# Embedding by units of time, separate places for the first two units, and a new order of work in a Mamba-style tower on one core

**Profile.** One profiled execution on the slowest core, in us unless ns is written; L12 is line 12 of the kernel. 1 busy time (PEld: TensorE's weight loads), 2 busy tenths in 40 slices (PEclk: granted clock), 3 DMA queues, 4 the chain that ended last, 5 costly groups with the idle time before them and its releaser, 6 DMA issues.

```text
span 858.9 us, 13009 instructions
## 1 busy us (share of the span) xinstructions
PE 737.6 (86%) x3887; PEld 338.4 (39%) x3887; DVE 709.2 (83%) x1158; ACT 536.8 (62%) x985; POOL 569.1 (66%) x732
## 2 busy tenths in 40 slices
PE   7676768999998999989999999899899898898782
PEld 4444413334334344353343343433533434223361
DVE  5477718989989889889799898898897988987687
ACT  0374585867868877777677778677777876113231
POOL 0274883885987968868869778599688785312233
PEclk9985769999999999999999999999999999899996
DMA  8100593883965847848739468668395594686011
GB/s 289 56 26 13 121 222 95 198 222 82 222 178 130 210 107 176 216 122 207 210 82 216 114 163 217 169 145 228 94 211 142 118 234 119 139 225 148 7 38 56
DMA packets 59785, 128.06 MB, mean 149 GB/s; under 512 B 9812, under 2 KB 15236, under 8 KB 59204
## 3 DMA queue, kind: packets, MB, share of 16 engines
q1 hardware_dynamic: 59716, 127.23, 58.8%
HBM read 74.48 MB, written 52.72 MB: 148 GB/s over the span
## 4 chain that ended last, share of the span: by engine, by line
PE 27%; POOL 26%; DVE 21%; ACT 10%; issue 8%; SPq 5%; DMA 2%; POOLq 0%; DVEq 0%; ACTq 0%
POOL pads L633 13%; POOL xi L633 4%; POOL late L648 4%; DVE late L1331 4%; PE dense_ps L911 3%; PE readout L949 3%; PE decay L963 3%; PE dense_ps L1007 3%; ACT prods L766 2%; SPq L519 2%; PE sums L988 2%; PE dense_ps L901 2%; DVE xs L1242 2%; PE dense_ps L927 2%; ACT pads L758 1%
## 5 line engine op out<-in xcount | busy, mean ns | idle before, releaser
L766 ACT ACTIVATE prods<-pads,par_sb 128x384 f32<-128x384 f32 x276 | 156.6, 608 | 25.0 <-POOL xi L633 16.6
L901 PE MATMUL dense_ps<-xT,win_sb 128*128 128x384 f32 x384 | 151.2, 521 | 20.2 <-ACT gate_sb L739 10.5
L633 POOL TENSOR_TENSOR pads<-pads,prods 128x384 f32<-128x384 f32 x138 | 149.4, 1083 | 28.6 <-ACT prods L766 15.5
L633 POOL TENSOR_TENSOR xi<-xi,prods 128x384 f32<-128x384 f32 x138 | 138.1, 1011 | 13.9 <-ACT prods L766 0.5
L1335 DVE TENSOR_TENSOR late<-inject,late 128x1024 f32<-128x1024 f32 x88 | 107.8, 1225 | 9.2
L974 PE MATMUL inject<-late,lu 28*64 28x512 f32 x768 | 111.0, 649 | 1.6 <-DVE late L1335 0.5
L1331 DVE SCALAR_TENSOR_TENSOR late<-decay,late 128x1024 f32<-128x1024 f32 x88 | 106.8, 1214 | 5.0 <-PE decay L963 4.6
L901 PEld LDWEIGHTS dense_ps<-xT,win_sb 128*128 128x128 f32 x384 | 67.7, 194 | 102.7 <-DVE xs L1289 23.7
L949 PE MATMUL readout<-late,lq 128*48 128x512 f32 x384 | 106.5, 630 | 0.8 <-DVE late L1321 0.7
L963 PE MATMUL decay<-late,cst_sb 24*64 24x512 f32 x704 | 100.2, 640 | 7.0 <-DVE late L1331 4.9
L648 POOL TENSOR_TENSOR late<-gate_sb,late 128x512 f32<-128x512 f32 x36 | 63.9, 1774 | 57.7 <-ACT late L814 57.6
(11 more groups left out here) (165 smaller groups left out, 1370.2 us busy)
## 6 DMA issues: line engine op xcount, KB each, us to landing
xd<-xs SPq DMA_DIRECT2D x48, 448.0 KB, 6.6
late<-xd SPq DMA_DIRECT2D x96, 224.0 KB
xd<-xs SPq DMA_DIRECT2D x48, 384.0 KB, 6.1
late<-xd SPq DMA_DIRECT2D x88, 192.0 KB
yd<-xs SPq DMA_DIRECT2D x48, 192.0 KB, 4.8
late<-yd SPq DMA_DIRECT2D x72, 128.0 KB, 4.2
late<-xd SPq DMA_DIRECT2D x88, 96.0 KB
win_sb<-w_in SPq DMA_DIRECT2D x4, 1024.0 KB, 7.2
```

The source lines that it names most:

```text
L633: nc.gpsimd.tensor_tensor(acc, acc, by_time(prods[:, m % CRING, :]), ALU.add).then_inc(added, 1)
L766: nc.scalar.activation(prods[:, m % CRING, :], pads[:, v, c, SEQS * k:SEQS * k + UT], ACT.Copy, scale=par_sb[:, l % 2, w + k:w + k + 1]).t ...
L901: mm = nc.tensor.matmul(dense_ps[:, b, 0:UT], win_sb[:, k, o:o + P], xT[:, k, UT * i:UT * i + UT], start=(k == 0), stop=(k == KH - 1))
```

**Timings so far.**

| what | before |
|---|---|
| median of 3 runs | 856.77 us |
| profiled execution, its own time | 860.68 us |
| span of the profile | 858.9 us |
| PE busy | 737.6 us (86%) |
| VectorE (DVE) busy | 709.2 us (83%) |
| GpSimd (POOL) busy | 569.1 us (66%) |
| ScalarE (ACT) busy | 536.8 us (62%) |
| DMA traffic | 128.06 MB, mean 149 GB/s |

**Task.**

```python
h = silu(patches @ W1 + b1) @ W2 + b2          # (32, 36, 256)
x = layernorm(h) * in_norm_g + in_norm_b
for l in range(4):
    xn = layernorm(x) * ln_g[l] + ln_b[l]
    x_inner, res = split(xn @ in_proj_w[l].T)   # 512 + 512
    x_inner = silu(x_inner)
    for c in range(2):                          # causal, 4 taps
        x_inner = silu(causal_dwconv(x_inner, conv_w[l, c], conv_b[l, c]))
    dt_raw, B, C = split(x_inner @ x_proj_w[l].T)
    dt = softplus(dt_raw * dt_proj_w[l] + dt_proj_b[l])
    for t in range(36):                         # state (32, 512, 16)
        s = s + dt[t] * (s * A + x_inner[t] * B[t])
        y[t] = sum(s * C[t])
    y = layernorm(y + x_inner * D[l]) * g + b
    x = x + (y * sigmoid(res)) @ out_proj_w[l].T
a = gelu(x @ op1_w.T + op1_b) @ op2_w.T + op2_b + h
h = layernorm(h + a)
return layernorm(h + fp8_matmul(h, ffn_w) + ffn_b)
```

**Modification.** The embedding is cut by units of time instead of by images: products and Silu passes of one unit are items of their own (`emb`, k, j and `hidden`, k, m), those of unit 0 first and those of units 1 and 2 later in the list. The preparation of the first two units gets tables of its own (`PRE0_AT`, `PRE1_AT`), as do the loads of unit 0 (`LOAD0_AT`) and the start of each head tile (`HEAD_FROM`); all other tables get new numbers. ScalarE waits for one thing more, the product `crep` of the unit before, ahead of a unit's second convolution. What is computed stays the same.

```diff
-E_SEQS = [(0, 11), (11, 22), (22, 32)]
+E_STEPS = SEQ // UNITS
-SCAN_AT = {"read": (-1.73, -1.23, -0.43, -0.1, 2.75, 3.64, 4.75, 5.31),
-           "step": (-1.12, -0.65, -0.14, 1.46, 3.05, 4.55, 4.95, 5.72), "aload": (-1.61, -1.06, 1.27, 2.78),
-           "uload": (-1.28, -0.97, 1.18, 4.78)}
+SCAN_AT = {"read": (-2.04, -1.92, -0.73, -0.46, 0.92, 3.23, 4.39, 5.16),
+           "step": (-1.82, -1.03, -0.67, 0.86, 2.94, 4.11, 4.55, 5.77), "aload": (-1.08, -0.44, 0.99, 3.55),
+           "uload": (-1.25, -0.2, 1.22, 2.72)}
...
-          "sabs": (-6.73,), "sexp": (-6.52,), "sln": (-6.37,), "dt": (-5.34,), "proda": (-4.76,),
-          "storea": (-2.55, -2.42, -2.98, -3.01), "xnat": (-5.32, -4.38, -4.24), "prodb": (-4.24,), "iadd": (-2.77,),
-          "storeb": (-1.75, -1.89, -1.5, -1.3), "storei": (-0.83, -0.98, -0.79, -0.55), "w_in": (-5.71,), "w_x": (-5.12,),
-          "rows": (0.18,)}
-FIRST = 2.69
+          "sexp": (-6.32,), "sln": (-5.68,), "dt": (-5.42,), "proda": (-4.75,), "storea": (-3.32, -3.58, -3.49, -2.75),
+          "xnat": (-4.99, -4.69, -4.64), "prodb": (-4.15,), "iadd": (-2.9,), "storeb": (-2.63, -0.55, -1.96, 0.76),
+          "storei": (-0.7, -0.85, -1.05, 0.31), "w_in": (-7.04,), "w_x": (-1.06,), "rows": (0.77,)}
+PRE0_AT = {...
+           "sabs": (-9.55,), "sexp": (-8.05,), "sln": (-7.33,), "dt": (-6.75,), "proda": (-5.3,),
+           "storea": (-13.21, -6.27, -10.92, -13.14), "xnat": (-6.69, -6.33, -5.98), "prodb": (-5.83,), "iadd": (-5.62,),
+           "storeb": (-11.86, -9.96, -5.47, -10.92), "storei": (-9.85, -10.26, -5.52, -9.72)}
+PRE1_AT = {...}
+LOAD0_AT = {"aload": (-5.44, -4.61, 1.15, 1.34), "uload": (-10.5, -4.08, 1.32, 1.36)}
-HEAD_GAP = 3.06
+HEAD_FROM = {"tile": (-2.35, 3.33, 4.59, 9.59, 14.17, 16.12, 22.32, 23.13, 28.21)}
...
     def embed(k, tiles):
         t = EMB_FROM[tiles[0]]
+        for j in range(KP):
+            at(t + EMB_AT["emb"] + 0.15 * j if k else -60, "emb", k, j)
+        for m in range(KH):
+            at(t + EMB_AT["hidden"] + 0.1 * m if k else -59, "hidden", k, m)
         if k == 0:
-            for j in range(KP):
-                at(-60, "emb", j)
-            for j in range(2 * len(E_SEQS)):
-                at(-59, "hidden", j)
             at(t + EMB_AT["rowst"], "rowst")
     def pre(l, i):
-        t = 8 * unit(l, i) - (0 if l or i else FIRST)
-        for kind, times in PRE_AT.items():
+        t = 8 * unit(l, i)
+        for kind, times in (PRE_AT if t > 8 else PRE1_AT if t else PRE0_AT).items():
...
-            at(t + SCAN_AT["aload"][k], "aload", l, c)
-            at(t + SCAN_AT["uload"][k], "uload", l, c)
+            loads = SCAN_AT if t else LOAD0_AT
+            at(t + loads["aload"][k], "aload", l, c)
+            at(t + loads["uload"][k], "uload", l, c)
...
                         if c == 0 and unit(l, i):
                             taken(act, ("xnat", *divmod(unit(l, i) - 1, UNITS), 2))
+                            taken(act, ("crep", *divmod(unit(l, i) - 1, UNITS)))
...
-                    j = item[1]
-                    pe.wait_ge(patch_in[j], 32)
-                    for n, o in enumerate(emb_ps):
-                        k, m = divmod(n, KH)
-                        a, e = E_SEQS[k]
-                        mm = nc.tensor.matmul(o[:, 0:(e - a) * SEQ], w1_sb[:, j, P * m:P * m + P], patch[:, j, a * SEQ:e * SEQ],
+                    _, i, j = item
+                    if i == 0:
+                        pe.wait_ge(patch_in[j], 32)
+                    steps = patch[:, j].rearrange("p (q t) -> p q t", t=SEQ)[:, :, E_STEPS * i:E_STEPS * i + E_STEPS]
+                    for m in range(KH):
+                        mm = nc.tensor.matmul(emb_ps[KH * i + m][:, 0:UT], w1_sb[:, j, P * m:P * m + P], steps,
                                               start=(j == 0), stop=(j == KP - 1))
...
+                    if c % UTILES == 0:
+                        pe.wait_ge(emb_done, KH * (c // UTILES + 1))
                     if c == 0:
-                        pe.wait_ge(emb_done, 2 * len(E_SEQS))
```

**Estimate beforehand.** The prediction took the middle as bound by throughput (PE and VectorE nearly full) and the start by latency, one chain to the first inject matmul at 118 us. Sum: 857 - 9 - 4 = 844 us, between 828 and 858.

**Outcome.** Run time went up by 1.2%.

The kernel after the change takes 867.02 us (median of 4 runs, 864.43 to 869.85), the kernel before 856.88 us beside it (4 runs, 854.12 to 858.72): a ratio of 1.0122, 95% interval 1.0075 to 1.0168. It is slower, by some 10 us.

What follows compares the result with a forecast made beforehand.

Steps and rivals of the forecast that it cites:

- Step 1: Start, embedding: unit 0 needs one output pair, so it ends near 19 us, 13 us earlier; 9 us kept.
- Step 2: Start, unit 0's stores: first load of late behind five of twelve, first inject some 10 us earlier; 4 us counted.
- Step 3: Middle of the run and head: taken as unchanged within a few us.
- The rival named in the prediction: Eleven later units: new places cost about 1.5 us each, 861 us; chance 0.15 for slower by over 0.5%.

Runs made afterwards that it cites:

- two traces of after: The changed kernel, and the same kernel run again with nothing changed: the second measured 866.53 us, ratio 1.0102 to the kernel before.
- second trace of before: The kernel before, run again with nothing changed, for a second trace: 856.11 us, span 854.3 us.

**Why the prediction was wrong.**

The prediction was 844 us, from a start that gains 13 us; measured were 867.02 us, 10 us more than before. The main cause is that new start: with the old start put back and every other new place kept, the kernel took 861.63 us (1.0024 of before, 0.9989 to 1.0059), and the whole change beside it 866.53 us (1.0102, 1.0062 to 1.0141), so the start makes some 5 to 7 us of the loss. It brings the first chunk (three time steps) forward, but puts back the preparation of the second group of four chunks, unit 1, which everything from the third chunk on waits for.

**The main cause, and what shows it.** In the kernel after, VectorE's first step of the scan comes 7.8 us earlier than before (112.61 us against 120.41), its third chunk 7.3 us later (154.69 against 147.37) and the fourth 10.0 us later (172.92 against 162.87). On VectorE and TensorE the third chunk stands, in both lists, behind work of unit 1 that follows its x projection (the product of the convolved input with `x_proj_w`). In the new list three gate projections of unit 1 and its second input projection stand ahead of its first convolution, and GpSimd's 30 us of convolution sums start at 104.60 us instead of 99.11 and the x projection at 135.13 instead of 130.78. With the gate projections alone put back the sums started at 102.36 us, with the whole front of unit 1's preparation put back at 99.99. TensorE does nothing for 4.20 us ahead of the x projection, its granted clock over 100 to 140 us is 0.67, where the two traces of before have 0.83 and 0.74, and the projection's 24 matmuls take 5.30 us instead of 2.87. Start and clock together make its end 6.8 us later, nearly all of the 7.3. The fourth chunk loses 2.7 us more. In that stretch the DMA queue issues the load `yd`, which VectorE adds to the scan's sums, only at 160.57 us, behind three stores of unit 1, and VectorE waits 1.86 us for it; that this explains all of the 2.7 was not tried.

With only that front of unit 1's preparation (history, projections, convolutions and first stores) at its old places, the third chunk steps at 146.14 and the fourth at 162.07 us, so the lateness of both is made by those places. That run as a whole took 1.0070 of before (1.0043 to 1.0097), some 3 us less than the whole change, and that within overlapping intervals. In its trace the seven stores of unit 1 issue in one row of 9.40 us ahead of the next loads, for which VectorE waits 6.88 us, and the first chunk of unit 1 steps only 2.7 us earlier. So the start's 5 to 7 us are shown, and what makes the third and fourth chunk late is shown; that their lateness is what the kernel's end pays for is not.

**Step 1, the embedding ends 13 us earlier and 9 are kept: the keeping failed.** The first half is right: the first product behind the Silu starts at 20.75 us instead of 32.15, 11.4 us earlier. But the prediction took the other two thirds of the patch products to move into gaps of TensorE. The list says otherwise, and could have been read: the products of unit 1 have the place -15.04 - 11.09 = -26.13 and those of unit 2 -8.88 - 11.09 = -19.97, both ahead of unit 0's first input projection at -19.06. TensorE runs all of it first, 7.90 and some 7.8 us, and the input projection starts at 46.69 us against 47.32 and 48.27 in the two traces before. Unit 0's x projection starts at 72.23 us against 71.68 and 72.88. Of the 11.4 us nothing that can be told from the scatter of two traces is left.

**Step 2, the first load ahead of most stores, first inject matmul 10 us earlier, 4 kept: the size was off by a quarter to a third, and the worth was nil.** The first inject matmul (it brings new input into the scan's state) starts at 111.45 us, 6.6 to 7.8 us earlier than in the two traces of before. The load ahead of it is behind five stores, 7.89 us of issue, near the 8 estimated. With the gate projections of unit 1 alone back at their old, later places, the first chunk came 15.3 us later than after (127.86 us), the third only 1.8 us later, and the timed runs were no slower (1.0063 of before, 1.0026 to 1.0100). The first chunk was not on the path that sets the end: the scan of unit 0 is held to the preparation of unit 1. The prediction followed the chain to the first inject matmul and stopped there.

**Step 3, middle and head unchanged within a few us: right, as far as the runs tell.** From the second chunk of unit 1 to that of unit 9 the two traces of after take 460.85 and 463.23 us, those of before 466.15 and 468.85, and the run with the old start and all other places new 466.24: no loss, and no gain that the new places would bring by themselves. With the head alone at its old places the ratio was 1.0075 (1.0048 to 1.0103), so the new head costs at most some 4 us, and its interval overlaps that of the whole change.

**The rival named in the prediction** (slower, since the new places cost each later unit 1.5 us) had the right side for the wrong reason: over eight units that would be 12 us, and the traces show none of it.

**What stays open.** How much of the late start is the order and how much the clock that follows from the idle TensorE was not separated: 4.35 and 2.43 us in the x projection are read from the traces alone. No run had unit 1's front early and its stores apart, so whether this start can beat the old one is not known. ScalarE's added wait for `crep` stood in every run with new places and was not taken out alone; the run with unit 1's front put back had it too, and its third chunk was early.

**What to carry to other kernels.**

A chain should be followed past the first result that gets earlier, to the next thing that waits for two chains: here the third chunk waited for the next unit's preparation, and 7.8 us on the first chunk bought nothing. When engines walk one ordered list, what is moved "into a gap" runs at the place that its number gives it, so compare that number with the item that should profit before counting a gain. And busy time saved on engines that are not the fullest need not show: 48 us less on two of them brought no gain that can be told from the scatter of the traces.

**What the runs showed of the hardware.**

In the new order VectorE and GpSimd run fewer of the instructions side by side that both read SBUF, and these got shorter. These are groups by line and operation (count, then busy us and mean ns of one, then idle time before). The second trace of before:

```profile
L1331 DVE SCALAR_TENSOR_TENSOR late<-decay,late 128x1024 f32<-128x1024 f32 x88 | 106.8, 1214 | 3.9 <-PE decay L963 3.5
...
L648 POOL TENSOR_TENSOR late<-gate_sb,late 128x512 f32<-128x512 f32 x36 | 62.6, 1738 | 56.5 <-ACT late L814 56.4
...
L1302 DVE SCALAR_TENSOR_TENSOR xs<-xs,cb 128x512 f32<-128x512 f32 x48 | 53.3, 1130 | 0.8
...
L1310 DVE TENSOR_TENSOR xs<-xs 128x1536 f32<-128x1536 f32 x12 | 28.2, 2352 | 0.4
```

and after:

```profile
L1350 DVE SCALAR_TENSOR_TENSOR late<-decay,late 128x1024 f32<-128x1024 f32 x88 | 107.0, 1216 | 25.1 <-PE decay L982 25.0
...
L664 POOL TENSOR_TENSOR late<-gate_sb,late 128x512 f32<-128x512 f32 x36 | 46.6, 1295 | 45.5 <-ACT late L832 42.9 <-issue 2.4
...
L1321 DVE SCALAR_TENSOR_TENSOR xs<-xs,cb 128x512 f32<-128x512 f32 x48 | 35.9, 769 | 0.8
...
L1329 DVE TENSOR_TENSOR xs<-xs 128x1536 f32<-128x1536 f32 x12 | 21.8, 1815 | 0.4
```

Same shapes, same counts: VectorE's operations with both inputs in SBUF (`xs`) fall from 1130 to 769 and from 2352 to 1815 ns, GpSimd's gate product from 1738 to 1295 ns, while VectorE's step, one of whose inputs (`decay`) comes from PSUM, keeps 1214 and 1216 ns. The Trainium skill, "GPSIMD Engine Reference", section 1. Specifications, says that GpSimd shares its SBUF interfaces with VectorE and that instructions of VectorE with two SBUF inputs contend with it. The trace agrees: the forms of VectorE that lost most time have two SBUF inputs, 1130 to 769 ns the first of them. What runs beside them decides. In the second trace of before, 24 of these 48 ran mostly beside a convolution sum or a gate product of GpSimd and took 1401 and 1647 ns in the mean; the other 24, alone or beside a one-column instruction of GpSimd, took 748 and 746. After, 3 of the 48 ran beside a sum or a gate product. Not every such form gained: the product `xs<-xs` of 128x512 went from 739 to 913 ns. Yet 27.6 us less of VectorE and 20.6 of GpSimd bought no clear gain in the middle of the run: from 560 to 620 us TensorE is busy for 55.35 of 60 us, more than either, and VectorE now waits for it (25.0 us ahead of the step, where it was 3.5).

The clock made a late start later. The 24 small matmuls of unit 1's x projection took 2.87 us where TensorE had been busy before them and the granted clock was 1.00 (131 to 134 us), and 5.30 us behind 4.20 us of idling, with the granted clock at 0.50 (135 to 140 us): 1.85 times, near the 2 between the two levels, 2.4 and 1.2 GHz. The Trainium skill, "TensorE: Matmul & The Clock Gate", section What's actually happening, has these two levels and puts the lower one down to an idle engine. The trace agrees: the granted clock was 1.00 from 130 to 131 us, TensorE was idle from 130.93 us on, and the projection ran at 0.50; over 100 to 140 us it is 0.67 after and 0.83 before, with TensorE busy for 24.93 and 29.72 of 40 us.
